# A decoder's third phase: another order of its first steps, and matmuls of constants whose results nobody reads

**Profiler page.** The page is one execution under the profiler, slowest core; times in us unless marked ns, Lnnn a source line. Parts: engine busy times, 40 slices in busy tenths (PEclk is TensorE's granted clock), DMA queues, the critical chain, the costliest instruction groups (busy, mean ns, idle before and its releaser), DMA issues. The chain is left out here.

```text
span 1628.2 us, 42878 instructions
## 1 busy us (share of the span) xinstructions
PE 1426.7 (88%) x15385; PEld 1059.5 (65%) x15385; DVE 1213.9 (75%) x2848; ACT 1122.1 (69%) x2842; POOL 578.0 (36%) x623
## 2 busy tenths in 40 slices
PE   2358999999999999999966999578899999999995
PEld 0125777777777767777755888455667767776663
DVE  3999889898988888866554655457778898887665
ACT  1127998888888888999943656335667767777653
POOL 0011424343524343313025000435546656444452
PEclk9999999999999999999987999758999999999997
DMA  6733131423232131100122222120000110000000
GB/s 177 160 92 80 49 89 47 105 53 78 67 79 61 44 86 47 66 21 15 60 73 64 58 60 60 56 69 18 10 22 12 36 36 11 22 22 2 22 9 14
DMA packets 78012, 87.56 MB, mean 54 GB/s; under 512 B 11120, under 2 KB 67312, under 8 KB 73328
## 3 DMA queue, kind: packets, MB, share of 16 engines
q1 hardware_dynamic: 70192, 72.58, 17.6%
q0 software_dynamic: 4096, 8.40, 1.8%
q10 hardware_dynamic: 3520, 3.84, 0.7%
HBM read 66.97 MB, written 17.83 MB: 52 GB/s over the span
## 5 line engine op out<-in xcount | busy, mean ns | idle before, releaser
L893 ACT ACTIVATE pr<-P,nm 128x256 f32<-128x256 f32 x512 | 237.7, 490 | 3.9 <-DVE nm L1043 3.9
L1932 ACT ACTIVATE et<-P 128x1024 f32<-128x1024 f32 x128 | 131.2, 1025 | 105.6 <-PE P L1725 105.4
L1043 DVE TENSOR_REDUCE nm<-P 128x4 f32<-128x1024 f32 x128 | 156.4, 1222 | 51.1 <-PE P L694 51.0
L324 POOL TENSOR_TENSOR rstd<-ve,mhalf 128x1 f32<-128x1 f32 (+2 forms) x83 | 76.8, 927 | 227.9 <-DVE ve L319 227.5
L877 ACT COPY ptS<-P 128x512 f32<-128x512 f32 x256 | 136.6, 585 | 27.0 <-PE P L708 26.5
L708 PE MATMUL P<-ident,pr 128*128 128x128 f32 x1024 | 139.2, 279 | 8.7 <-issue 6.6
L868 ACT ACTIVATE pr<-pr,ri 128x256 f32<-128x256 f32 x256 | 118.7, 522 | 36.8 <-DVE pr L1034 36.2
L692 PE MATMUL P<-kt_w,qt_b 64*128 64x128 f32 x1024 | 126.7, 309 | 2.8 <-ACT pr L893 2.7
L708 PEld LDWEIGHTS P<-ident,pr 128*128 128x128 f32 x1024 | 109.7, 141 | 25.3 <-issue 12.8
L2085 DVE TENSOR_REDUCE qS<-P 128x8 f32<-128x1024 f32 x64 | 78.4, 1226 | 61.1 <-PE P L1718 60.0
L607 POOL TENSOR_TENSOR kv_w<-kv_w,r_w1h 128x512 f32<-128x512 f32 x48 | 61.1, 1273 | 164.2 <-DVE pr L1034 164.2
(11 more groups left out here) (323 smaller groups left out, 4207.8 us busy)
## 6 DMA issues: line engine op xcount, KB each, us to landing
kv_w<-scr_v SPq DMA_DIRECT2D x16, 1024.0 KB, 8.0
r_w1h<-scr_r SPq DMA_DIRECT2D x16, 1024.0 KB, 10.8
xt<-scr_xs SPq DMA_DIRECT2D x71, 64.0 KB, 1.8
scr_ys<-yt SPq DMA_DIRECT2D x71, 64.0 KB, 1.5
x<-in_x SPq DMA_DIRECT2D x8, 256.0 KB, 9.8
scr_v<-mixing SPq DMA_DIRECT2D x8, 256.0 KB, 2.0
scr_r<-mixing SPq DMA_DIRECT2D x8, 256.0 KB, 2.0
xb<-in_x SPq DMA_DIRECT2D x8, 256.0 KB, 4.5
```

Of the source, the lines that this page charges most:

```text
L324: nc.gpsimd.tensor_tensor(rstd[:, k, lo:hi], ve[:, k, lo:hi], mhalf[:, lo:hi], ALU.pow).then_inc(S[rs_sem], 1)
L893: e = nc.scalar.activation(pr[:, s % 3, h * KEYS:(h + 1) * KEYS], scores(s)[:, h // 2, (h % 2) * KEYS:(h % 2 + 1) * KEYS], ACT.Exp, bias=n ...
L1043: nc.vector.tensor_reduce(nm[:, s % 3, 0:4].rearrange("p (a h) -> p a h", a=2), scores(s).rearrange("p a (h k) -> p a h k", k=KEYS), AX.X, ...
L1932: nc.scalar.activation(et[:, u % 4, :, :, :], scoresT, ACT.Exp).then_inc(S["h_exp"], 1)
```

**Old kernel.**

| | before |
|---|---|
| median of 3 runs | 1643.44 us (1642.57 to 1644.09) |
| the profiled execution | 1629.94 us, its span 1628.2 us |
| TensorE, VectorE, ScalarE, GpSimd busy in the span | 88%, 75%, 69%, 36% |
| mean granted TensorE clock | 0.961 |
| third phase, from the barrier | 1035 us to the end |

**Reference program.**

```python
    x = x + _L0_ffn_ref(_layernorm(x, axis=-1), ...)
    x = x + _L1_attn_ref(_layernorm(x, axis=-1), L1_attn_mask, L1_attn_Wq, ...)
...
def _L1_attn_ref(x, mask, Wq, Wk, Wv, gq, bq, gk, bk, Wo, bo):
    q = (x @ Wq.T).reshape(N, L, H, D).transpose(0, 2, 1, 3)   # k and v alike
    q = _layernorm(q, gq, bq)                                  # over the 8 channels of a head
    k = _layernorm(k, gk, bk)
    scores = jnp.einsum('nhld,nhmd->nhlm', q, k) * SM_SCALE
    scores = jnp.where(causal, scores, NEG)
    attn = jax.nn.softmax(scores, axis=-1)
    out = jnp.einsum('nhlm,nhmd->nhld', attn, v)
    return out.transpose(0, 2, 1, 3).reshape(N, L, EMB) @ Wo.T + bo
```

**Change tried.** In the tables, the steps of group 0 and group 1 move to other slots. The gathers of sequences 1 to 3 of group 1 are issued 3 to 4 slots (the last pair 2 slots) later, and the bias addition of group 0 in slot 4 instead of -3. The normings of parts 1 and 2 end in slots -2 and 1 instead of 0 and 2. The transposed queries of group 0 go through PSUM bank 6 beside the keys in bank 7, in the same slot. The q and k projections of group 1 use both banks in one slot instead of bank 7 in two. `fill(n)` issues n matmuls of the identity with the weights `wD` (128x384) into bank 5, which nobody reads: 4 at the start, 1 after each of the first three projections, 2 after the first transposes, and 1 in each of slots 0 to 3.

```diff
--- before.py
+++ after.py
@@ -86,16 +86,16 @@
         "sum0": -40, "sum1": -38, "sum2": -30, "sum3": -29, "stat0": -28, "stat1": -27, "nm": -26, "xn0": -26, "xn1": -26,
         "dxt": -25, "bias": -25, "qk0": -24, "qk1": -23, "qk2": -22, "qk3": -21, "square": -21, "v": -19, "reduce": -20,
         "guess": -18, "inv0": -18, "inv1": -16, "inv2": -15, "kn": -14, "qn": -13,
-        "qp0": None, "qp1": None, "kt0": -13, "qt0": -12, "kt1": -11, "kt2": -7, "qt2": -6, "qt1": -5, "kt3": -2, "qt3": -1}
+        "qp": None, "kt0": -13, "qt0": -12, "kt1": -11, "kt2": -7, "qt2": -6, "qt1": -5, "kt3": -2, "qt3": -1}
 SELF_BY_SLOT = {
     0: {**{name: None for name in ("stat0", "stat1", "nm", "xn0", "xn1", "dxt", "qk0", "qk1", "qk2", "qk3", "square", "v",
-                                   "reduce", "guess", "inv0", "inv1", "inv2", "kn", "qn", "qt0")},
+                                   "reduce", "guess", "inv0", "inv1", "inv2", "kn", "qn", "qt0", "qt1", "qt2", "qt3")},
         "load": -44, **{f"gather{k}": at for k, at in enumerate((-16, -16, -15, -15, -11, -11, -10, -10))},
-        "sum0": -12, "sum1": -11, "sum2": -10, "sum3": -6, "bias": -3,
-        "kt0": -5, "kt1": 0, "qt1": 1, "kt2": 2, "qt2": 2, "kt3": 4, "qt3": 5},
-    1: {"load": -43, **{f"gather{k}": at for k, at in enumerate((-9, -9, -8, -8, -7, -7, -5, -5))},
-        "sum0": -1, "sum1": 0, "sum2": 0, "sum3": 1, "stat0": 1, "stat1": 1, "nm": 2, "xn0": 2, "xn1": 2,
-        "dxt": 3, "bias": 7, "qk0": None, "qk1": None, "qk2": None, "qk3": None, "qp0": 3, "qp1": 4, "square": 4, "v": 5,
+        "sum0": -12, "sum1": -11, "sum2": -10, "sum3": -6, "bias": 4,
+        "kt0": -5, "kt1": 0, "kt2": 1, "kt3": 2},
+    1: {"load": -43, **{f"gather{k}": at for k, at in enumerate((-9, -9, -5, -5, -4, -4, -3, -3))},
+        "sum0": -1, "sum1": 0, "sum2": 1, "sum3": 1, "stat0": 1, "stat1": 1, "nm": 2, "xn0": 2, "xn1": 2,
+        "dxt": 3, "bias": 7, "qk0": None, "qk1": None, "qk2": None, "qk3": None, "qp": 4, "square": 4, "v": 5,
         "reduce": 5, "guess": 5, "inv0": 5, "inv1": 6, "inv2": 6, "kn": 6, "qn": 6,
         "kt0": 7, "qt0": 7, "kt1": 8, "qt1": 8, "kt2": 9, "qt2": 11, "kt3": 12, "qt3": 13},
     2: {**{f"gather{k}": 1 + k // 2 for k in range(2 * GS)},
@@ -109,8 +109,8 @@
 FRONT = {"pow": (-12, -11, -10, -6), "nm": (-11, -10, -8, -4), "dx": (-10, -9, -7, -3), "qkv": (-9, -8, -6, -2)}
 PARTS = ((0, 1), (1, 2), (2, 4))
 PART_AT = ({"square": -9, "reduce": -9, "guess": -9, "inv0": -8, "inv1": -7, "inv2": -7, "kn": -7, "qn": -7},
-           {"square": -8, "reduce": -3, "guess": -3, "inv0": -3, "inv1": -2, "inv2": 0, "kn": 0, "qn": 0},
-           {"square": -2, "reduce": 1, "guess": 1, "inv0": 1, "inv1": 2, "inv2": 2, "kn": 2, "qn": 2})
+           {"square": -8, "reduce": -3, "guess": -3, "inv0": -3, "inv1": -2, "inv2": -2, "kn": -2, "qn": -2},
+           {"square": -2, "reduce": 0, "guess": 0, "inv0": 0, "inv1": 0, "inv2": 1, "kn": 1, "qn": 1})
 
 
 LOCAL = {"load": -10, "e_stat0": -8, "e_stat1": -4, "e_stat2": -2, "e_stat3": 0, "e_nm0": -7, "e_nm1": -3, "e_nm2": -1,
@@ -121,7 +121,7 @@
                           for name, at in (("e_stat", -7), ("e_nm", -6), ("v", -3))},
               "e0": -5, "e1": -3, "e2": 1, "e3": 2, "ft_eps0": 15, "ft_nm0": 16}
 
-BANK7_H = ("dxt", "qp0", "qp1", "v", "kt0", "qt0", "kt1", "qt1", "kt2", "qt2", "kt3", "qt3", "e0", "e1", "e2", "e3", "ft", "fmm")
+BANK7_H = ("dxt", "qp", "v", "kt0", "qt0", "kt1", "qt1", "kt2", "qt2", "kt3", "qt3", "e0", "e1", "e2", "e3", "ft", "fmm")
 FIRST_H, LAST_H = -50, UNITS_H + 20
 
 
@@ -1567,6 +1567,11 @@
             qk_bank = P[:, 5, 2 * T:4 * T]
             turned = P[:, 6, :]
 
+
+            def dx_bank(b):
+                return P[:, 6 if b == 1 else 4, 0:T]
+
+
             def filled(name, g):
                 return h7[name, g] + 1
 
@@ -1697,18 +1702,27 @@
                 def quads(t):
                     return t.rearrange("p (a j) r -> p a (j r)", a=4)
 
+
+
+                def fill(n):
+                    for _ in range(n):
+                        nc.tensor.matmul(P[:, 5, 0:384], ident[:, :], wD[:, :], start=True, stop=True)
+
+                fill(4)
                 for s in range(FIRST_H, LAST_H):
                     for b in range(GS):
                         if s == FRONT["qkv"][b]:
                             pe.wait_ge(S["p_dx_read"], b + 1)
                             nc.tensor.matmul(P[:, b, 0:384], xTd[:, b * T:(b + 1) * T], wD[:, :], start=True,
                                              stop=True).then_inc(S["p_qkv"], 1)
+                            if b < GS - 1:
+                                fill(1)
                     for b in range(GS):
                         if s == FRONT["dx"][b]:
                             pe.wait_ge(S["d_xn"], b + 1)
                             if b >= 2:
-                                pe.wait_ge(S["p_dx_read"], b - 1)
-                            nc.tensor.transpose(P[:, 4 + b % 2, 0:T], xnD[:, b, :], ident[:, :]).then_inc(S["p_dx"], 1)
+                                pe.wait_ge(S["p_dx_read"], {2: 1, 3: 3}[b])
+                            nc.tensor.transpose(dx_bank(b), xnD[:, b, :], ident[:, :]).then_inc(S["p_dx"], 1)
 
 
                     def score(u, n, j):
@@ -1738,12 +1752,11 @@
                         if local:
                             pe.wait_ge(S["h7_read"], filled(f"e{b}", g))
                             pe.wait_ge(S[f"in_kt{g % 2}"], 16 * 4 * GS * (g // 2 + 1))
-                        elif s:
-                            pe.wait_ge(S["h7_read"], max(filled(f"{name}{b}", g) for name in ("kt", "qt")
-                                                         if (name, b, g) != ("qt", 0, 0)))
+                        elif g:
+                            pe.wait_ge(S["h7_read"], max(filled(f"{name}{b}", g) for name in ("kt", "qt")))
                         else:
-                            pe.wait_ge(S["h7_read"], filled("kt0", 0))
-                            pe.wait_ge(S["p_qt_read"], 1)
+                            pe.wait_ge(S["h7_read"], filled(f"kt{b}", 0))
+                            pe.wait_ge(S["p_qt_read"], b + 1)
                     if 0 <= u < UNITS_H:
                         pe.wait_ge(S["h_q2"], u + 1)
                         if u:
@@ -1766,6 +1779,9 @@
                         if j == 0 and 0 <= s < UNITS_H + 2:
                             m.then_inc(S["h_half"], 1)
                             pe.wait_ge(S["h_half"], s + 1)
+
+                    if 0 <= s < 4:
+                        fill(1)
 
 
                     u = s - 4
@@ -1806,6 +1822,8 @@
                         pe.wait_ge(S["h_ot"], u + 1)
                         if u >= 2 and u % 2 == 0:
                             pe.wait_ge(S["h_on"], u // 2)
+                        if u == 0:
+                            pe.wait_ge(S["p_qt_read"], GS + 1)
                         for t in range(2):
                             m = nc.tensor.transpose(turned[:, (2 * (u % 2) + t) * T:(2 * (u % 2) + t + 1) * T],
                                                     ot[:, u % 2, t, :], ident[:, :])
@@ -1848,15 +1866,16 @@
                         bank7_free("dxt", g)
                         pe.wait_ge(S["d_xn"], GS * g + GS)
                         turn(bank7, xnD).then_inc(S["h7"], 1)
-                    for k in range(2):
-                        g = self_at(s, f"qp{k}")
-                        if g is not None:
-                            bank7_free(f"qp{k}", g)
-                            pe.wait_ge(S["h7_read"], filled("dxt", g))
-                            for b in (2 * k, 2 * k + 1):
-                                m = nc.tensor.matmul(bank7[:, b % 2 * 256:b % 2 * 256 + 256], xTd[:, b * T:(b + 1) * T],
-                                                     wD[:, 0:256], start=True, stop=True)
-                            m.then_inc(S["h7"], 1)
+                    g = self_at(s, "qp")
+                    if g is not None:
+                        bank7_free("qp", g)
+                        pe.wait_ge(S["h7_read"], filled("dxt", g))
+                        pe.wait_ge(S["p_qt_read"], GS)
+                        for b in range(GS):
+                            m = nc.tensor.matmul(P[:, 7 - b // 2, b % 2 * 256:b % 2 * 256 + 256], xTd[:, b * T:(b + 1) * T],
+                                                 wD[:, 0:256], start=True, stop=True)
+                            if b % 2:
+                                m.then_inc(S[("h7", "p_qt")[b // 2]], 1)
                     g = self_at(s, "v")
                     if g:
                         bank7_free("v", g)
@@ -1871,9 +1890,15 @@
                             bank7_free(f"kt{b}", g)
                             pe.wait_ge(S["d_qkn"], 2 * part_of(g, b) + 1)
                             turn(bank7, quads(kS[:, b])).then_inc(S["h7"], 1)
-                            if (g, b) == (0, 0):
-                                pe.wait_ge(S["d_qkn"], 2)
```

(35 more changed lines are left out.)

**Estimate beforehand.** From the barrier to about 1095 us it saw a chain of short waits through GpSimd, VectorE and ScalarE, TensorE behind at half clock; order 6 + clock 6 - products 2 = 10 us, giving 1633.5 us, 1625 to 1643 in 8 of 10.

**After the run.** New time over old: 0.9965, so close to no change.

The changed kernel took 1639.04 us (median of 20 executions, 1636.18 to 1643.54), the kernel before 1645.53 us (median of 20, 1641.83 to 1650.10). The ratio is 0.9965, 95% interval 0.9957 to 0.9974: faster by 0.35%, about 5.8 us.

What follows compares the result with a forecast made beforehand.

Steps and rivals of the forecast that it cites:

- Three waits at the front: Behind the third phase's barrier: gathers ahead of a power (about 2 us), a 1.94 us VectorE step, TensorE's 2.29 us wait go.
- The third part: In the slots behind the barrier: the third part likewise moves a slot ahead, put at 1.5 us.
- The clock as the products' return: Behind the barrier: clock rises 10 to 25 us earlier, TensorE's own work on the chain halves, some 6 us back.
- What the products cost: On TensorE behind the barrier: 1.65 us each at half clock, nine between real work, about 2 us on the path.
- The forecast of the other side: Products don't hold the clock: nine are 15 us in TensorE's queue, mostly exposed, about 1648 us; slower given 0.10.

**Why the prediction was right in direction and too large.**

The main cause of the gain is the new order. Alone it ran at a ratio of 0.9954 to the kernel before (0.9939 to 0.9970); the products of constants alone, in the old order, ran at 0.9993 (0.9981 to 1.0006); the two together at 0.9965 (0.9957 to 0.9974). The prediction was 1633.5 us, 10 us faster; the kernel took 1639.04 us, inside the range of 1625 to 1643, and was 5.8 us faster by the ratio. Slots are compared below by the start of their maximum, VectorE's reduction of the slot's scores, in us after the barrier of the third phase.

- **Three waits at the front: right.** The prediction took about 2 us from the gathers that stood ahead of a power on GpSimd, the rest from a VectorE step beside GpSimd's bias addition and from the 2.29 us for which TensorE waited for the second keys: about 4.5 us together. The power now follows its variance after 0.1 us where it followed after 3.0 us, the VectorE step takes 0.19 us where it took 1.94, and TensorE does not wait for the second keys. With the order alone the first maximum started 2.3 us sooner after the barrier (24.65 against 26.91 us) and the second 3.9 us sooner (29.74 against 33.59).
- **The third part: right direction, and more came.** The prediction gave 1.5 us to norming the third and fourth sequences a slot earlier. That work now stands in the slot before, so the lead of the order alone over the kernel before first fell, from 3.9 us in slot 1 to 2.3 us in slot 2, and then grew to 7.6 us in slot 3: 3.8 us net. TensorE's wait for the keys fell from 4.09 to 2.16 us, and the 0.87 us of waiting for a PSUM bank between keys and queries went. In slot 4 came 2.2 us more. In slots 3 and 4 the order alone had a granted clock of 1.00, the kernel before 0.50 for most of the time, so part of these gains is the clock's; no run separates it. At the last slot 8.5 us were left, where the prediction had 6 for the order.
- **The clock as the products' return: the step that failed.** The prediction had the products raise the clock 10 to 25 us earlier and so bring 6 us back, for 2 us of cost. (Half of 10 to 25 us, halved, is 2.5 to 6.3 us; it took the upper end.) The clock did rise earlier, but the order does that by itself. By the granted clock the first long stretch at full clock (20 us and more) began at 53.8 us after the barrier in the kernel before, at 35.2 us with the order alone, and at 39.1 us with order and products, later than without them. With the products alone, in the old order, the clock was up at 18.8 to 29.0 us, at 35.8 to 42.7 us and from 49.5 us on, but the waits for VectorE and GpSimd stayed (TensorE still waited 2.19 us for the second keys, the power on GpSimd still stood behind three gathers), and the lead was 2.7 us in slot 7 and 1.0 us in the last slot, and 0.4 us by the timed medians, where 6 us had been forecast. On top of the new order the products brought no lead at all. They do raise the clock at first: with four of them at the start of the phase it first rose at 5.0 us after the barrier, without them at 18.1 us. The Trainium skill, "TensorE: Matmul & The Clock Gate" (section "What's actually happening"), says that the throttled state is the default and activity releases it; the granted clock here agrees. Here shorter waits brought the clock up for long without added work.
- **What the products cost: 2 us forecast, about 4 in the traces.** At slot 0 it was not TensorE's queue that cost. With the nine products ahead of slot 0 (four at the start, five between real work) TensorE's scores of slot 0 are recorded as ended at 23.4 us, 1.2 us sooner than with the order alone (24.6 us). But their news came at 26.0 us, and so the first maximum started 1.3 us later (25.99 against 24.65 us); the news of the transposes behind them came at 28.9 us, 4.5 us after their recorded end. With the four in slots 0 to 3 as well, the news of the scores too was held until 28.9 us, and the first maximum started another 3.0 us later (28.97 us). In slot 7 the order alone led the kernel before by 10.4 us, the order with the nine by 10.0 us and the changed kernel by 6.4 us, so nearly all of the cost goes with the four, and 3.0 us of it are there in slot 0 already, in this pause: TensorE's work of slot 0 is recorded as ended and its semaphore updates come 3 to 5 us later. Why the four bring the scores into the pause is not shown. At the last slot the changed kernel was 4.2 us behind the order alone (549.2 against 545.0 us). The timed medians differ by 2 to 3 us and their intervals overlap, so the timed runs alone do not show a cost; what they do exclude is the net gain of 4 us that the prediction had for the products. With the nine and without the four the kernel took 1636.49 us (ratio 0.9955), as fast as with no products at all.
- **The forecast of the other side** (products exposed at half clock, 1648 us) did not come: four of the thirteen ran where TensorE had no data yet, the clock rose, and with the nine ahead of slot 0 the scores of slot 0 are recorded as ended sooner than without.

The sum in the traces: 8.5 for the order, less 4.2 for the products, 4.3 us; the timed runs give 5.8 us, with an interval of 4.3 to 7.1 (0.26% to 0.43% of 1645.5).

Shown is that the pause in slot 0 comes in both profiles of the changed kernel, that it is there for the transposes with the new order and the nine products, and that its end moves with the end of GpSimd's gathers (2.9 us sooner when two of eight were taken out of the run). Moving the gathers did not pay: 1639.90 us, ratio 0.9970 (0.9961 to 0.9979), with a second pause behind the gathers in their new place. Why the order alone, with the same run of eight gathers, has no such pause is open; TensorE was at half clock in the part of that run in which the changed kernel was at full clock, which is a difference and not a proof.

**What to carry to other kernels.**

Before adding work to keep a clock up, shorten the waits that let it fall, and measure the two changes apart: here the order gave the time and raised the clock with it, and the added work took about 4 us of it back by the traces, nearly all of it with the four products that stood inside the slots. Count a part's waits over the whole slot, the PSUM bank that has to be emptied between two transposes and TensorE's order behind it included, not only the slot number that moves, and look whether the slot before pays for the move. Compare phases from a common event and over more than one profile of the kernel before: the first one here was 12 us off every timed execution in stretches that the change does not touch.

**What the runs showed of the hardware.**

- TensorE's semaphore updates can come microseconds after the recorded end of its work. In the changed kernel three updates of work that the profile ends between 1078.3 and 1080.1 us came together at 1083.12 to 1083.26. The Trainium skill, "Perfetto Trace Analysis" (section on the Tensor Engine instruction), says that the end of a matmul in the profile is an estimate and that its semaphore is pushed when PSUM acknowledges the bytes; the trace agrees that the two are different times, here up to 4.8 us apart. Without a pause they are close: with the new order alone the update of the same scores came 0.03 us after their recorded end.
- Each such pause stood beside a run of GpSimd's indirect DMAs issued back to back: in all eight profiles every wait of over 2 us on VectorE or ScalarE with the releaser "remote" ended during such a run or within 2 us behind it. Here is one from the timeline of the changed kernel ahead of the barrier, in code that the change does not touch; the news comes 1.4 us after the last DMA is issued (775.80 + 0.96 us):

```profile
774.53 0.96 POOL L649 DMA_INDIRECT scr_xs<-xnC,slot_in  x1 [0.31 <-issue]
775.80 0.96 POOL L649 DMA_INDIRECT scr_xs<-xnC,slot_in  x1 [0.30 <-issue]
...
778.14 1.23 DVE L1043 TENSOR_REDUCE nm<-P 128x4 f32<-128x1024 f32 x1 [5.48 <-remote]
```

- Pauses at about 682, 778 and 852 us appeared in all seven profiles of executions of 1634 to 1645 us and not in the one of 1629.94 us, which ran through the same eight DMAs at 671 to 682 us without one. So a run of these DMAs does not always hold the updates; what decides it is not known from these runs.
